# Experts of a decoder layer computed in blocks of two pairs

**Profile.** The page is one execution under the profiler, slowest core; times in us unless marked ns, Lnnn a source line. Parts: engine busy times, 40 slices in busy tenths (PEclk is TensorE's granted clock), DMA queues, the critical chain, the costliest instruction groups (busy, mean ns, idle before and its releaser), DMA issues.

```text
span 307.8 us, 7737 instructions
## 1 busy us (share of the span) xinstructions
PE 255.4 (83%) x2687; PEld 170.6 (55%) x2687; DVE 191.7 (62%) x544; ACT 138.2 (45%) x335; POOL 128.2 (42%) x184
## 2 busy tenths in 40 slices
PE   4799998939999899879999289999999997980840
PEld 4654487827887787756547145555555554530520
DVE  2699358747888797954578115555557775660790
ACT  2413169585664756844652044444444443410031
POOL 8900004490002017357577303555555553552690
PEclk9999999997999999996999869999999999995895
DMA  7999996500000002474232243444444432204941
GB/s 227 331 346 348 351 208 97 167 1 4 2 4 2 2 5 69 142 259 131 96 107 95 86 103 112 131 117 127 124 122 118 121 104 72 77 28 137 347 163 51
DMA packets 37664, 39.53 MB, mean 128 GB/s; under 512 B 5331, under 2 KB 35455, under 8 KB 37632
## 3 DMA queue, kind: packets, MB, share of 16 engines
q1 hardware_dynamic: 33792, 30.66, 35.4%
q0 software_dynamic: 3840, 8.43, 7.6%
HBM read 27.49 MB, written 13.68 MB: 134 GB/s over the span
## 4 chain that ended last, share of the span: by engine, by line
PE 49%; DVE 20%; SPq 8%; DMA 6%; issue 6%; ACT 4%; POOL 4%; POOLq 0%; DVEq 0%
PE psum L758 10%; PE psum L774 6%; PE psum L519 6%; PE psum L743 4%; DVE region_w L985 4%; DVE negmax L981 4%; POOL sorted_rows L1376 3%; PE psum L662 3%; PE psum L567 2%; PE psum L694 2%; SPq L431 2%; SPq L397 2%; SPq L443 2%; DMA region_q<-in_ctx_dram 2%; SPq L444 2%
## 5 line engine op out<-in xcount | busy, mean ns | idle before, releaser
L1404 POOL DMA_INDIRECT routed_rows<-region_w,dest x48 | 47.7, 993 | 58.9 <-DVE region_w L1079 58.3
L758 PE MATMUL psum<-big,region_q 128*64 x192 | 50.3, 385 | 0.0
L1265 ACT ACTIVATE region_q<-psum,nw 128x128 f32<-128x128 f32 x96 | 30.1, 364 | 22.2 <-PE psum L743 18.9
L1376 POOL DMA_INDIRECT sorted_rows<-region_v,row_i x32 | 31.6, 987 | 9.8 <-issue 7.8
L758 PEld LDWEIGHTS psum<-big,region_q 128*64 128x64 f32 x192 | 26.4, 139 | 14.5 <-issue 1.2
L760 PE MATMUL psum<-big,region_q 128*64 128x256 f32 x128 | 33.9, 388 | 0.0
L1269 ACT ACTIVATE region_q<-psum 128x128 f32<-128x128 f32 x48 | 13.4, 278 | 44.9 <-PE psum L760 44.9
L774 PE MATMUL psum<-big,region_q 128*64 x96 | 31.0, 404 | 0.2 <-DVE region_q L1072 0.2
L1069 DVE TENSOR_TENSOR region_q<-psum,region_q 128x128 f32<-128x128 f32 x48 | 13.9, 289 | 27.3 <-ACT region_q L1269 27.3
L743 PE MATMUL psum<-ident,region_q 128*128 128x128 f32 x96 | 21.8, 310 | 9.4 <-DMA region_q<-sorted_rows 9.4
L1134 ACT ACTIVATE region_w<-psum 128x512 f32<-128x512 f32 x35 | 19.3, 596 | 21.1 <-PE psum L680 18.3
(11 more groups left out here) (209 smaller groups left out, 581.9 us busy)
## 6 DMA issues: line engine op xcount, KB each, us to landing
big<-in_L_ffn_w_dram SPq DMA_DIRECT2D x3, 2560.0 KB, 20.1
region_q<-sorted_rows SPq DMA_DIRECT2D x96, 64.5 KB
big<-routed_rows SPq DMA_DIRECT2D x8, 512.0 KB, 8.2
big<-in_L_ffn_w_dram SPq DMA_DIRECT2D x3, 768.0 KB, 8.0
sorted_rows<-fill SPq DMA_DIRECT2D x1, 2064.0 KB, 27.0
big<-in_L_ffn_w_dram SPq DMA_DIRECT2D x3, 512.0 KB, 6.2
res<-in_x_dram SPq DMA_DIRECT2D x2, 512.0 KB, 4.4
out_dram<-res SPq DMA_DIRECT2D x8, 128.0 KB, 1.7
```

The source lines that it names most:

```text
L758: mm(bank[2 + i % 2][0:HT, 0:GU], xe_T[i % 2][:, c, 0:HT], big[:, c * GU:][:, bass.ds(at, GU)], start=(c == 0), stop=(c == KC - 1), tile_p ...
L1265: ins = a.activation(xe_T[i % 2][:, c, :], bank[i % 2][:, c * P:(c + 1) * P], ACT.Copy, scale=nw[:, c:c + 1])
L1376: g.indirect_dma_start(sorted_rows[:, :], bass.IndirectOffsetOnAxis(ap=row_i[:, t, k:k + 1], axis=0), send[:, t, k, :], None).then_inc(sor ...
L1404: g.indirect_dma_start(routed_rows[:, :], bass.IndirectOffsetOnAxis(ap=dest[:, i:i + 1], axis=0), y_e[i], None, bounds_check=last_row, oob ...
```

**Starting point.**

- median of three runs: 312.01 us (309.35 to 313.26)
- profiled execution: its own time: 310.07 us
- its span in the profile: 307.8 us
- TensorE clock granted, mean: 0.945
- busy: TensorE, VectorE, ScalarE, GpSimd: 83%, 62%, 45%, 42% of the span
- chain that ended last: TensorE, VectorE, SyncE's queue, DMA: 49%, 20%, 8%, 6%

**Computes.**

```python
h = rmsnorm(x) * norm_w                     # 1024 tokens x 256
scores = softmax(h @ router_w.T)            # 32 experts
topk_w, topk_ids = top_k(scores, 4); topk_w /= sum(topk_w)
for each expert e, for the tokens xs sent to it:
    g, u = split(xs @ w1[e])                # 256 -> 2 x 128
    ys = (silu(g) * u) @ w2[e]              # 128 -> 256
routed[token] = sum over its four experts of topk_w * ys
shared = (silu(h @ sg) * (h @ su)) @ sd
out = layernorm(x + routed + shared)
```

**Change tried.** The 48 pairs become 24 blocks of two. A block's rows lie in one of four buffers (the same eight pairs in all), are loaded by three DMAs in the first 16 blocks and by four in the last 8, and two or four addresses are read by one instruction. TensorE's iteration is now: the four transposes of the rows of block `b + 2`, the two of the activations of block `b`, the eight gate and up products of block `b + 1`, the four down products of block `b`. ScalarE's and VectorE's operations span both pairs, but for the weighting and the copies of weights, which stay one a pair. The loops of SyncE, VectorE and ScalarE are written out. The diff, cut to its core:

```diff
-    RING = 8
-    ROUNDS = NT // RING
+    BLOCKS = NT // 2
+    FIXED = E // 2
+    SLOTS = 4
+    ROUNDS = BLOCKS // SLOTS
...
-        rows_in = [take(ROW) for _ in range(RING)]
-        xe_T = [take(KC * P).rearrange("p (c n) -> p c n", c=KC) for _ in range(2)]
-        silu_e = [take(I) for _ in range(2)]
-        act_e = [take(I) for _ in range(2)]
-        act_T = [take(P) for _ in range(2)]
+        rows_in = [take(2 * ROW).rearrange("p (n c) -> p n c", n=2) for _ in range(SLOTS)]
+        xe_T = [take(KC * 2 * P).rearrange("p (c n) -> p c n", c=KC) for _ in range(2)]
+        act_T = [take(2 * P) for _ in range(2)]
...
-        y_e = [region_w[:, i * D:(i + 1) * D] for i in range(RING)]
+        y_e = [region_w[:, i * 2 * D:(i + 1) * 2 * D].rearrange("p (n d) -> p n d", n=2) for i in range(SLOTS)]
+        silu_e = [region_w[:, 2048 + 2 * I * i:2048 + 2 * I * (i + 1)].rearrange("p (n i) -> p n i", n=2) for i in range(2)]
+        act_e = [region_w[:, 2560 + 2 * I * i:2560 + 2 * I * (i + 1)].rearrange("p (n i) -> p n i", n=2) for i in range(2)]
...
-            def rows_at(j):
-                return nc.values_load(start_at[0:1, j:j + 1] if isinstance(j, int) else start_at[0:1, bass.ds(j, 1)],
-                                      engines=(SP_ENGINE,), min_val=0, max_val=E * T - HT,
-                                      skip_runtime_bounds_check_because="a tile's first row is clamped to its expert's rows")
+            def rows_at(b):
+                j, n = (2 * b, 2) if b < FIXED else (E + 4 * (b - FIXED), 4)
+                return nc.values_load_multi_w_load_instructions(
+                    start_at[0:1, j:j + n], engines=(SP_ENGINE,), min_val=0, max_val=E * T - HT,
+                    skip_runtime_bounds_check_because="a tile's first row is clamped to its expert's rows")[1]
+            def load_rows(b, at):
+                slot = b % SLOTS
+                for n in range(2):
+                    load(rows_in[slot][0:HT, n, :], sorted_rows[bass.ds(at[n], HT), :], row_in[slot])
+                if b < FIXED:
+                    load(rows_in[slot][HT:P, :, :], first_rows[:, 2 * b:2 * b + 2, :], row_in[slot])
+                else:
+                    for n in range(2):
+                        load(rows_in[slot][HT:P, n, :], sorted_rows[bass.ds(at[2 + n], HT), :], row_in[slot])
...
-            first = [rows_at(j) for j in range(RING)]
+            first = [rows_at(b) for b in range(SLOTS)]
             sp.wait_ge(sorted_written, 16 * TT * TOP)
-            for j in range(RING):
-                load(rows_in[j][0:HT, :], sorted_rows[bass.ds(first[j], HT), :], row_in[j])
-                load(rows_in[j][HT:P, :], sorted_rows[j * T:j * T + HT, :], row_in[j])
-            def next_rows(j, i, second):
-                at = rows_at(j)
-                sp.wait_ge(e_yw, j - RING + 1)
-                sp.dma_start(rows_in[i][0:HT, :], sorted_rows[bass.ds(at, HT), :]).then_inc(row_in[i], 16)
-                sp.dma_start(rows_in[i][HT:P, :], sorted_rows[bass.ds(second(j), HT), :]).then_inc(row_in[i], 16)
-            with sp.Fori(1, E // RING) as r:
-                for i in range(RING):
-                    next_rows(r * RING + i, i, lambda j: j * T)
-            with sp.Fori(E // RING, ROUNDS) as r:
-                for i in range(RING):
-                    next_rows(r * RING + i, i, lambda j: rows_at(j + BOTH))
-
-            for i in range(RING):
-                sp.wait_ge(row_out[i], 16 * ROUNDS)
-            sp.wait_ge(e_y, NT)
+            for b in range(SLOTS):
+                load_rows(b, first[b])
+            for b in range(SLOTS, BLOCKS):
+                at = rows_at(b)
+                sp.wait_ge(e_yw, 2 * (b - SLOTS + 1))
+                load_rows(b, at)
+
+            for slot in range(SLOTS):
+                sp.wait_ge(row_out[slot], 32 * ROUNDS)
+            sp.wait_ge(e_y, BLOCKS)
...
-            def transposed_in(n):
-                i = n % RING
-                pe.wait_ge(row_in[i], 32 * (n // RING + 1))
+            arrived = {}
+            for b in range(BLOCKS):
+                arrived[b] = arrived.get(b - SLOTS, 0) + 16 * (3 if b < FIXED else 4)
+
+            def transposed_in(b):
+                pe.wait_ge(row_in[b % SLOTS], arrived[b])
                 for c in range(KC):
-                    ins = tr(bank[i % 2][:, c * P:(c + 1) * P], rows_in[i][:, c * P:(c + 1) * P], ident[:, :])
+                    for n in range(2):
+                        at = (2 * c + n) * P
+                        ins = tr(bank[b % 2][:, at:at + P], rows_in[b % SLOTS][:, n, c * P:(c + 1) * P], ident[:, :])
                 ins.then_inc(e_xt, 1)
-            def find_weights(n):
-                return nc.values_load(weights_at[0:1, n:n + 1], engines=(PE_ENGINE,), min_val=0, max_val=(E - 1) * WE,
-                                      skip_runtime_bounds_check_because="the table is clamped to the last expert")
-            def second_weights(n):
-                return experts_v[:, n, :] if n < E else copied[(n - E) % RING]
-
-            def gate_up(n, at):
-                i = n % RING
-                pe.wait_ge(e_xT, n + 1)
-                if n >= E:
-                    pe.wait_ge(weights_copied, n - E + 1)
-                for c in range(KC):
-                    mm(bank[2 + i % 2][0:HT, 0:GU], xe_T[i % 2][:, c, 0:HT], big[:, c * GU:][:, bass.ds(at, GU)],
-                       start=(c == 0), stop=(c == KC - 1), tile_position=(0, 0))
-                    ins = mm(bank[2 + i % 2][HT:P, 0:GU], xe_T[i % 2][:, c, HT:P], second_weights(n)[:, c * GU:(c + 1) * GU],
-                             start=(c == 0), stop=(c == KC - 1), tile_position=(0, HT))
+            def find_weights(b):
+                j = 2 * b if b < FIXED else E + 4 * (b - FIXED)
+                return nc.values_load_multi_w_load_instructions(
+                    weights_at[0:1, j:j + 2], engines=(PE_ENGINE,), min_val=0, max_val=(E - 1) * WE,
+                    skip_runtime_bounds_check_because="the table is clamped to the last expert")[1]
+            def second_weights(b, n):
+                return experts_v[:, 2 * b + n, :] if b < FIXED else copied[2 * ((b - FIXED) % SLOTS) + n]
+
+            def gate_up(b, at):
+                pe.wait_ge(e_xT, b + 1)
+                if b >= FIXED:
+                    pe.wait_ge(weights_copied, 2 * (b - FIXED + 1))
+                gu, xT_b = bank[2 + b % 2], xe_T[b % 2]
+                for n in range(2):
+                    for c in range(KC):
+                        mm(gu[0:HT, n * GU:(n + 1) * GU], xT_b[:, c, n * P:n * P + HT], big[:, c * GU:][:, bass.ds(at[n], GU)],
+                           start=(c == 0), stop=(c == KC - 1), tile_position=(0, 0))
+                        ins = mm(gu[HT:P, n * GU:(n + 1) * GU], xT_b[:, c, n * P + HT:(n + 1) * P],
+                                 second_weights(b, n)[:, c * GU:(c + 1) * GU],
+                                 start=(c == 0), stop=(c == KC - 1), tile_position=(0, HT))
                 ins.then_inc(e_gu, 1)
-            def transposed_act(n):
-                i = n % RING
-                pe.wait_ge(e_act, n + 1)
-                tr(bank[4 + i % 2][:, 0:P], act_e[i % 2], ident[:, :]).then_inc(e_at, 1)
-
-            def down(n, at):
-                i = n % RING
-                pe.wait_ge(e_aT, n + 1)
-                if n >= 2:
-                    pe.wait_ge(e_yw, n - 1)
-                mm(bank[6 + i % 2][0:HT, 0:D], act_T[i % 2][:, 0:HT], big[:, KC * GU:][:, bass.ds(at, D)],
-                   start=True, stop=True, tile_position=(0, 0))
-                mm(bank[6 + i % 2][HT:P, 0:D], act_T[i % 2][:, HT:P], second_weights(n)[:, KC * GU:WE],
-                   start=True, stop=True, tile_position=(0, HT)).then_inc(e_y, 1)
+            def transposed_act(b):
+                pe.wait_ge(e_act, b + 1)
+                for n in range(2):
+                    ins = tr(bank[4 + b % 2][:, n * P:(n + 1) * P], act_e[b % 2][:, n, :], ident[:, :])
+                ins.then_inc(e_at, 1)
+
+            def down(b, at):
+                pe.wait_ge(e_aT, b + 1)
+                if b >= 2:
+                    pe.wait_ge(e_yw, 2 * (b - 1))
+                for n in range(2):
+                    mm(bank[6 + b % 2][0:HT, n * D:(n + 1) * D], act_T[b % 2][:, n * P:n * P + HT],
+                       big[:, KC * GU:][:, bass.ds(at[n], D)], start=True, stop=True, tile_position=(0, 0))
+                    ins = mm(bank[6 + b % 2][HT:P, n * D:(n + 1) * D], act_T[b % 2][:, n * P + HT:(n + 1) * P],
+                             second_weights(b, n)[:, KC * GU:WE], start=True, stop=True, tile_position=(0, HT))
+                ins.then_inc(e_y, 1)
             pe.wait_ge(ld_early, 16 * (KC + 1))
             pe.wait_ge(ld_late, 3 * 16 * (KC + 1))
             for key in (("tables", 0), ("u", 3), ("sd", 3)):
                 pe.wait_ge(*READ[key])
-            w = {0: find_weights(0), 1: find_weights(1)}
+            w = {0: find_weights(0)}
```

(158 more changed lines are left out.)

**Effect.** The edit cost 4.6% of the run time.

The changed kernel is slower: 327.48 us (median of four runs, 324.02 to 329.47) against 311.56 us of the kernel before in four runs; ratio 1.0464, interval 1.0403 to 1.0524. The forecast was 319 us, range 309 to 326.

A forecast was written before the change was run, and what follows sets the result against it. Taken as the bound: the cycle from weighting through loading rows to the last down product, over two blocks. Terms -1, +4, +2 and +1.5 to 2 us give about +7 us: 319 us, range 309 to 326.

The forecast's parts named there:

- this circle over two blocks: Weighting, issues, landing, transposes and products of the expert loop: 8.3 us per two blocks, 4.15 us a block early.
- TensorE's work in a block: TensorE in the expert loop: same products, half the transitions between transposes and column-tiled products, 3.5 to 3.6 us a block.
- a way to 305 us: Faster issues and shorter landing let TensorE alone pace blocks at 3.5 us: some 9 us gained less 2.
- from the last down product to the first issue: End of a block to SyncE's first load: 1.33 us as before plus 0.48 us for the second weighting.
- from first to third issue: SyncE's loads of one early block: the third issue starts about 1.1 to 1.3 us after the first.
- TensorE's part of the circle: TensorE's work in iteration b+2, after the rows land, up to its last down product: 3.3 us.
- the landing: Load of a block's rows, from issue to arrival: 2.05 us, taken from the profile of the kernel before.
- The early circle: Two blocks among the 13 early ones: 8.3 us, losing 0.3 us a block, +4 us in all.
- The last eight blocks: A fourth issue adds up to 0.66 us: about 4.45 us a block, 0.2 more each, +2 us in all.
- The old pace of the last 16 pairs: Kernel before, late pairs: SyncE paces them with issues 1.04 us apart, some 4.2 to 4.3 us a block's worth.
- The ends: Filling the pipeline with wider stages and sending the last two results: 1.5 to 2 us lost.
- The first blocks: Three blocks on preloaded rows at the start of the loop: 0.3 us gained each, -1 us in all.

**Why the prediction was right in direction and wrong in size.**

The main cause of the 4.6% lost (14.7 us in the expert loop) is that the loads of the rows lost their lead, the time between asking for rows and needing them. In the changed kernel a block's rows are asked for when the block four earlier is weighted, at the end of TensorE's iteration, and are needed only one iteration later. The circle of products, weighting, three or four issues, landing and transposes takes 9.25 us for two blocks, 4.63 us a block, while TensorE has only about 3.54 us of work in it, and the kernel before needed 3.85 us for two early pairs. That it is the lead was measured from both sides. With six row buffers instead of four, and all else as changed but for two more buffers of results, TensorE waits for no rows in the middle of the loop, a block takes 3.54 us and the kernel 302.56 us: some 22 us less than with four, and less than the 309.99 us of the kernel before. With single pairs as before, but the lead cut by two pairs, the kernel takes 337.16 us against 309.99.

Point by point:

- That the new pace would be set by this circle over two blocks, and not by TensorE: right. After the change TensorE waits for rows at every block of the middle of the loop, busy 39.5 of 50 us where it was busy for all 50.
- That TensorE's work in a block would be 3.5 to 3.6 us: right, 3.54 us with six buffers. The forecast named a way to 305 us, with a landing short enough for TensorE alone to pace the blocks. Six buffers give nearly that time (302.56 us), but by their longer lead and not by a shorter landing.
- The terms from the last down product to the first issue (1.81 us forecast, 218.91 to 220.52: 1.61 measured), from first to third issue (1.1 to 1.3 forecast, 1.19 measured) and TensorE's part of the circle (3.3 forecast, 3.23 measured) were near.
- The term that failed is the landing, taken as 2.05 us from issue to arrival, after a single load of the kernel before. The last load of an early block is now twice as large, and lands in 2.8 to 3.9 us, 3.2 on average over the five circles from 196.88 to 243.08 us. With the stores of the results taken away a small load took 2.1 us and a wide one 2.7 us, so 0.6 us is size. The rest came with other traffic: about 0.15 us with the stores alone, and more in the two landings during which a 16 KB packet of instructions was loaded as well (3.5 and 3.9 us). The early circle came out at 9.24 us and not 8.3, a loss of 0.78 us a block and not 0.3: 10.9 us in 14 blocks where 4 in 13 were forecast.
- The last eight blocks were forecast to lose 2 us and lost 3.0. The circle was 9.27 us and not 8.9, its landing 2.2 to 2.5 us and not 2.05.
- The old pace of the last 16 pairs was forecast from SyncE's issues, 1.04 us apart, as 4.2 to 4.3 us for two pairs. The 1.04 us hold inside a pair; from pair to pair the queue took 2.26 us, over the ten pairs whose issues the chain before has from 244.00 to 266.60 us. TensorE still had some lead to spend and waited for rows at three pairs only: the first 12 of these pairs took it 2.16 us each, 4.31 for two, and the last four, with no more rows to transpose, 1.27 us each. So the price was near, though the queue was slower than taken.
- The ends: filling the pipeline cost 0.8 us, and from the last down product to the read-back 5.4 us passed instead of 5.0. That is 1.2 us, where 1.5 to 2 were forecast. The first blocks gained 0.3 us, where 1 was forecast. These small terms were not tried one by one.

The Trainium skill, "DMA: Bandwidth & Descriptors", section "Anatomy of one DMA — SWDGE (gpsimd) path", puts one DMA that GpSimd issues at about 2.0 us fixed plus its bytes over 436 GB/s; that would be, as an estimate by the page, 2.15 us for 66 KB and 2.3 us for 132 KB. The trace agrees for the small loads (2.1 us with the stores away) and not for the wide ones (2.7 us); both kinds go out on SyncE's queue here.

The Trainium skill, "DMA: Bandwidth & Descriptors", section "Rules for kernel authors", has "Issue the DMA early, do compute, wait on its semaphore late". With four buffers the issue came one iteration before the wait, and the traces agree that this is too late by about 1.1 us a block.

**What to carry to other kernels.**

The number of bytes buffered is not the lead. A ring keeps its size when its entries get twice as large, but a slot then comes free only at the end of a block, and the blocks in the pipeline hold two of the four: count, from the trace, the time from the release of a slot to the first use of its refill, and set it against release, all issues and the landing. When that circle is longer than the engine's work in the iterations it spans, its length over the number of iterations it spans is the new pace; take the landing for the size of load that the change makes and under its traffic, not for the load of before. If the circle is the pace, more entries help at once: two more took 22 us off here. That faster operations off the circle would not help follows from the chain, but no run here tried it.

**What the runs showed of the hardware.**

- A load of 64 partitions with two rows of 258 words (129 KB) took 2.7 us from issue to landing with no stores beside it, one of 64 partitions with one row (64.5 KB) 2.1 us. With indirect stores of results beside them, wide loads on the chain took 2.8 to 3.9 us, and the two over 3.5 us were those during which a 16 KB packet of instructions was loaded; a small load with both beside it took 3.95 us.
- Issues of loads with an address from a register followed each other after 0.66 us, the one with a fixed address after 0.52 us, in a single queue (211.65, 212.32, 212.84). In the kernel before, reading one address ahead of each late issue made that 1.04 us; with several addresses read by one instruction the four late issues of a block followed each other after 0.65 us. With six buffers the late blocks took 3.58 us where two late pairs of before took 4.31 us, so SyncE no longer set the pace there.
- Six transposes in a row and then twelve column-tiled products took 3.54 us, against 3.85 us for twice three transposes and six products in the order of before; the instructions of the products started 0.21 us apart in both. Which part of the change gives the 0.3 us was not tried by itself.
